# First attention on float16 pairs in 32-row tiles, with unread products at set places

**Trace summary.** The page is one execution under the profiler, slowest core; times in us unless marked ns, Lnnn a source line. Parts: engine busy times, 40 slices in busy tenths (PEclk is TensorE's granted clock), DMA queues, the critical chain, the costliest instruction groups (busy, mean ns, idle before and its releaser), DMA issues. The chain is left out here.

```text
span 955.6 us, 19582 instructions
## 1 busy us (share of the span) xinstructions
PE 876.2 (92%) x7334; PEld 465.2 (49%) x7334; DVE 731.0 (76%) x1675; ACT 601.4 (63%) x1230; POOL 173.4 (18%) x131
## 2 busy tenths in 40 slices
PE   3999889999999999999998887899999999998797
PEld 2344433344344334345544443566666666665444
DVE  7857877788888888735457876699899899898655
ACT  5534323566666667674635645798888888887264
POOL 4010130023432451400002530000000000000154
PEclk9999979999999999999999999899999999999999
DMA  5020342542552451011210100578878777777101
GB/s 122 1 89 3 109 120 51 96 71 61 107 94 57 92 97 42 13 68 47 88 45 0 45 1 1 97 140 123 139 128 147 126 142 131 135 137 133 24 1 45
DMA packets 176918, 75.60 MB, mean 79 GB/s; under 512 B 154648, under 2 KB 172744, under 8 KB 175304
## 3 DMA queue, kind: packets, MB, share of 16 engines
q1 hardware_dynamic: 176824, 74.36, 39.2%
HBM read 30.53 MB, written 5.85 MB: 38 GB/s over the span
## 5 line engine op out<-in xcount | busy, mean ns | idle before, releaser
L1025 ACT ACTIVATE PT<-bank 128x512 f32<-128x512 f32 (+2 forms) x320 | 154.4, 559 | 101.5 <-PE bank L1436 81.6
L1927 DVE CUSTOM_DVE_ANT_0 bank<-bank,stripS 128x128 f32<-128x128 f32 (+1 forms) x224 | 130.0, 605 | 28.0 <-PE bank L1360 27.0
L1631 PE MATMUL pair<-KH,QH 128*128 128x512 f16 (+3 forms) x576 | 116.1, 329 | 10.3 <-ACT P L1106 8.8
L1674 PE MATMUL bank<-PT,VH 128*128 128x128 f16 x1728 | 118.4, 220 | 3.5 <-DMA PT<-PS 3.4
L1674 PEld LDWEIGHTS bank<-PT,VH 128*128 128x128 f16 x1728 | 104.9, 99 | 20.7 <-DMA PT<-PS 4.9
L2091 DVE SCALAR_TENSOR_TENSOR PS<-P,rec,PS 128x1024 f16<-128x1024 f32 (+7 forms) x128 | 103.6, 810 | 13.8 <-ACT PS L1126 10.2
L1360 PE MATMUL bank<-KT,QT 96*128 96x512 bf16 (+2 forms) x336 | 103.0, 331 | 10.4 <-DVE MX L1927 8.5
L782 POOL TENSOR_TENSOR rstd<-veps,mhalf 128x4 f32<-128x4 f32 x12 | 12.3, 1022 | 518.5 <-DVE veps L1781 518.5
L1126 ACT ACTIVATE PS<-P,rec 128x1024 f16<-128x1024 f32 (+7 forms) x128 | 98.0, 766 | 7.2 <-DMA PT<-PS 3.6
L2066 DVE TENSOR_REDUCE mx<-pair 128x1 f32<-128x1024 f32 (+7 forms) x128 | 96.2, 752 | 7.4 <-PE pair L1633 5.4
L1417 PE MATMUL bank<-QT,KT 128*128 128x512 bf16 (+3 forms) x384 | 96.8, 327 | 3.0 <-ACT PT L1025 2.1
(11 more groups left out here) (186 smaller groups left out, 1623.7 us busy)
## 6 DMA issues: line engine op xcount, KB each, us to landing
KT<-qk_dram SPq DMA_DIRECT2D x21, 192.0 KB
stripS<-band_rows SPq DMA_DIRECT2D x28, 128.0 KB, 2.1
qk_dram<-parts SPq DMA_DIRECT2D x12, 256.0 KB, 2.2
stripT<-seq_dram SPq DMA_DIRECT2D x27, 88.0 KB, 8.4
q_raw<-w_gu SPq DMA_DIRECT2D x4, 512.0 KB, 10.5
w_raw<-w_dense SPq DMA_DIRECT2D x2, 1024.0 KB, 6.8
w_raw<-w_q SPq DMA_DIRECT2D x2, 1024.0 KB, 4.8
PT<-PS SPq DMA_TRANSPOSE x128, 3.7
```

The lines of the kernel that those rows point to most:

```text
L1025: act.activation(PT[:, n % 4, hs[0]:hs[-1] + 1, 0:ni], src, ACT.Exp).then_inc(s["s2_exp"], 1)
L1631: ins = pe.matmul(out, QH1[:, h % 2, l, P * ib:P * (ib + 1)], KH1[:, r, h // (H1 // GR), HALF * c:HALF * c + nj], start=(i == 0), stop=(i ...
L1674: ins = pe.matmul(to, VH1[:, l, jb, DH * grp:DH * (grp + 1)], turned_block(m, r, jb), start=(jb == 0 and i == 0), stop=(jb == nb - 1 and i ...
L1927: dve.tensor_tensor_reduce(out, out, stripS[:, h, HALF - nj:HALF], 1.0, LOWEST, ALU.add, ALU.max, mx).then_inc(s["s1_max"], 1)
```

**Starting point.**

| | before |
|---|---|
| median of 3 runs | 957.79 us (956.9 to 959.02) |
| the profiled execution | 957.63 us, span 955.6 us |
| PE busy | 876.2 us (92%) |
| DVE busy | 731.0 us (76%) |
| ACT busy | 601.4 us (63%) |

**Task.**

```python
q = _apply_rope((hidden_states @ Wq.T).reshape(B, S, H, D), cos, sin)   # H = 32, D = 8, S = 1024
k = _apply_rope((hidden_states @ Wk.T).reshape(B, S, H, D), cos, sin)
v = (hidden_states @ Wv.T).reshape(B, S, H, D)
...
scores = jnp.einsum('bhid,bhjd->bhij', q, k) * scale
bias = jnp.where(in_band, learnable_bias[:, jnp.clip(diag, 0, MAX_BIAS_LENGTH - 1)], 0.0)
scores = jnp.where(causal[None, None], scores + bias[None], -jnp.inf)
m = jnp.maximum(jnp.max(scores, axis=-1), off)
p = jnp.exp(scores - m[..., None])
denom = jnp.sum(p, axis=-1) + jnp.exp(off - m)
out = jnp.einsum('bhij,bhjd->bhid', p, v) / denom[..., None]
...
x = x + 0.5 * _L0_ffn_ref(_layernorm(x), ...)
x = x + _L0_attn_ref(_layernorm(x), ...)      # the change acts here
x = x + 0.5 * _L0_ffn_ref(_layernorm(x), ...)
x = x + 0.5 * _L1_ffn_ref(_layernorm(x), ...)
x = x + _L1_attn_ref(_layernorm(x), ...)
x = x + 0.5 * _L1_ffn_ref(_layernorm(x), ...)
```

**Modification.** Queries and keys are split into two float16 parts, high and low, and a contraction has 24 rows (high x high, low x high, high x low) plus two for the maximum in the second look. Head h of a group lies on partitions 32h to 32h+25, and products of two neighbouring heads stand next to each other in PE's order. The second look writes a pair of banks for two heads, and one exponential reads both. `keep_clock` products are added at units 0, 4 and 5 of each group. The value product of a unit 512 wide is cut into two halves with a first-look product between them. Two rounding steps of the split go, and the groups from 2 on are loaded in one go.

```diff
-TWO_ONES = struct.unpack("f", struct.pack("I", 0x3F803F80))[0]
+TWO_ONES = struct.unpack("f", struct.pack("I", 0x3C003C00))[0]
...
-QK_ROWS = 72
+QK_ROWS = 3 * D0
...
-        KT3 = z("KT3", [P, 3, GH, S], BF16)
-        QT0 = z("QT0", [P, GH, S], BF16)
+        K4 = z("K4", [P, NG, S], F16)
+        Q4 = z("Q4", [P, NG, S], F16)
...
+        PART_OF_ROW = ((0, 1, 0), (0, 0, 1))
+        SCORE_ROWS = QK_ROWS + 2
+
+        def head_rows(tile, g, h, rows, lo, n):
+            return tile[32 * h:32 * h + rows, g, lo:lo + n]
...
-        LOOK1 += [(g, h, k) for g in range(1, NG) for lo, hi in ((0, 4), (4, N1)) for h in range(GH) for k in range(lo, hi)]
+        LOOK_ORDER = ((0, 3, 1, 2), tuple(range(4, N1)))
+        LOOK1 += [(g, h, k) for g in range(1, NG) for order in LOOK_ORDER
+                  for h0 in range(0, GH, 2) for k in order for h in (h0, h0 + 1)]
...
-        LEAD, LEAD_FIRST, EARLY_PAIRS = 0, 6, 14
+        N2 = 2 * NU
+        LEAD, LEAD_FIRST, EARLY_PAIRS = 0, 6, 16
...
+        FIRST_TILES = 2 * 4
+        FILL = {0: 2, 4: 4, 5: 2}
+
+        def score_pair(i2):
+            return pair[2 if i2 < FIRST_TILES else 1 + i2 % 2]
...
-        RING_BANKS = (0, 1, 5)
+        RING_BANKS = (0, 1, 6)
...
-                for q, done in enumerate(("p_hi", "p_mid")):
+                for q, done in enumerate(("p_hi", "p_lo_d")):
...
             maxima_rows(0, 0)
-            load_group(1)
+            load_heads(1, 2, slice(0, S), qk_in[1])
+            load_heads(2, NG, slice(0, S), qk_in[2])
             for g in range(NG):
                 maxima_rows(g, 1)
-                if g + 2 < NG:
-                    load_group(g + 2)
...
-                    for u in (2 * half, 2 * half + 1):
-                        act.wait_ge(s["p_r1"], u + 1)
-                        copy(parts[:, u, 1, :, :], rt[:, u, :, :]).then_inc(s["p_mid"], 1)
...
-                pe.matmul(ring_bank(use)[:, 0:nj], queries(g)[0:ROWS, h, P * ib:P * (ib + 1)], KT3[0:ROWS, g % 3, h, j0:j0 + nj],
+                pe.matmul(ring_bank(use)[:, 0:nj], head_rows(Q4, g, h, QK_ROWS, P * ib, P), head_rows(K4, g, h, QK_ROWS, j0, nj),
                           start=True, stop=True).then_inc(s["s1"], 1)
...
-            def look2(g, u, k):
+            def look2(g, u, p):
...
-                    keep_clock(score_bank(i2), 12)
+                    keep_clock(score_pair(i2)[:, 0:HALF], 12)
+                elif u in FILL and p == 0 and i2 > FIRST_TILES:
+                    pe.wait_ge(s["s2_exp"], i2 - 1)
+                    keep_clock(score_pair(i2)[:, 0:HALF], FILL[u])
...
+                for j in range(2):
+                    h = 2 * p + j
+                    ins = pe.matmul(score_pair(i2)[:, HALF * j:HALF * j + ni], head_rows(K4, g, h, SCORE_ROWS, P * jb, P),
+                                    head_rows(Q4, g, h, SCORE_ROWS, i0, ni), start=True, stop=True, skip_group_check=True)
...
-                for h in range(GH):
-                    ins = pe.matmul(bank[ACC][32 * h:32 * (h + 1), i0 - HALF * half:i0 - HALF * half + ni], V32[:, g % 2, jb, h, :],
-                                    PT[:, n % 4, h, 0:ni], start=(jb == 0), stop=True, skip_group_check=True)
-                ins.then_inc(s["pv"], 1)
+                cuts = [(0, ni // 2), (ni // 2, ni)] if look and ni == HALF else [(0, ni)]
+                for lo, hi in cuts:
+                    for h in range(GH):
+                        ins = pe.matmul(bank[ACC][32 * h:32 * (h + 1), i0 - HALF * half + lo:i0 - HALF * half + hi], V32[:, g % 2, jb, h, :],
+                                        PT[:, n % 4, h, lo:hi], start=(jb == 0 and lo == 0), stop=True, skip_group_check=True)
+                    if hi == ni:
+                        ins.then_inc(s["pv"], 1)
+                    if lo == 0:
+                        for i in look:
+                            look1(i)
...
                         look2_bands(0, u, p)
+                        keep_clock(bank[6], 3)
...
-                        tiles = len(score_tiles(u))
-                        for k in range(tiles):
-                            look2(g, u, k)
-                            for i in ahead[k - 1:k] if k else []:
+                        for p in range(2):
+                            look2(g, u, p)
+                            for i in ahead[p:p + 1]:
                                 look1(i)
-                        look2_bands(g, u)
-                        values(NU * g + u - 1)
-                        for i in ahead[tiles - 1:]:
+                            look2_bands(g, u, p)
+                        values(NU * g + u - 1, ahead[2:3])
+                        for i in ahead[3:]:
                             look1(i)
...
-                def rest(u):
-                    dve.wait_ge(s["p_hi"], u + 1)
-                    dve.tensor_tensor(rt[:, u, :, :], rt[:, u, :, :], parts[:, u, 0, :, :], ALU.subtract).then_inc(s["p_r1"], 1)
```

More of the change, by code:

```diff
@@ L177, in build @@
         identb = keep("identb", [P, P], BF16)
+        identh = keep("identh", [P, P], F16)
         flipb = keep("flipb", [ROWS, STRIP_ROWS], BF16)
@@ L241, in build @@
         z = Zone(zone_z)
-        MT3 = z("MT3", [3 * GH, 2, S], BF16)
+        MTR = z("MTR", [2 * GH, 2, HALF], F16)
+        z.at = zone_z + 4096
         oS = z("oS", [P, S], F32)
         zone_kt = z.at
-        KT3 = z("KT3", [P, 3, GH, S], BF16)
-        QT0 = z("QT0", [P, GH, S], BF16)
+        K4 = z("K4", [P, NG, S], F16)
+        Q4 = z("Q4", [P, NG, S], F16)
         zone_v = z.at
@@ L256, in build @@
         stripT = z("stripT", [ROWS, 2, GH, STRIP], BF16)
-        M3 = z("M3", [P, TB, GH, 3], BF16)
-        mt = [z(f"mt{i}", [P, TB, GH], F32) for i in range(3)]
+        M2 = z("M2", [P, TB, GH, 2], F16)
+        mt = [z(f"mt{i}", [P, TB, GH], F32) for i in range(2)]
         EO = z("EO", [P, 2, TB, GH], F32)
@@ L279, in build @@
         rs = z("rs", [P, 2, HALF], F32)
[L280 removed]
+        parts = z("parts", [P, 4, 2, 2, HALF], F16)
         assert z.at <= 229344, z.at
[L282 to L284 removed]
         wa_raw = Zone(zone_z)("wa_raw", [P, KT, 4 * D], F32)
[L286 removed]
+        z = Zone(ln_zone + 8192)
         WQK = z("WQK", [P, 2, KT, 2, D], F16)
         WV = z("WV", [P, 2, KT, D], F16)
[L289 removed]
+        assert z.at <= ln_zone + 16384
         rope = Zone(zone_v)("rope", [P, 2, S], F32)
[L291 to L294 removed]
+        qk_dram = nc.dram_tensor("qk_dram", (2, 3, D0, H0, S), F16, kind="Internal").ap()
+        PART_OF_ROW = ((0, 1, 0), (0, 0, 1))
+        SCORE_ROWS = QK_ROWS + 2
+        def head_rows(tile, g, h, rows, lo, n):
+            return tile[32 * h:32 * h + rows, g, lo:lo + n]
         EXP_BLOCKS, PT_BLOCKS = 18, 24
@@ L344, in build @@
         AT_SUMS, AT_BACK, AT_ADD, AT_STATS, AT_APPLY, AT_TURN = MT + 3, MT + 4, MT + 4, MT + 5, MT + 6, MT + 7
-        OUT_BANKS = [5, 0, 2, 3]
+        OUT_BANKS = [6, 0, 2, 3]
         QUANT_AT = {5: (0, 1), 6: (2,), 7: (3,), 8: (4,), 9: (5,)}
@@ L393, in build, with half_ends @@
         LOOK1 = [(0, h + i, k) for h, k in PAIRS for i in range(2)]
-        LOOK1 += [(g, h, k) for g in range(1, NG) for lo, hi in ((0, 4), (4, N1)) for h in range(GH) for k in range(lo, hi)]
+        LOOK_ORDER = ((0, 3, 1, 2), tuple(range(4, N1)))
+        LOOK1 += [(g, h, k) for g in range(1, NG) for order in LOOK_ORDER
+                  for h0 in range(0, GH, 2) for k in order for h in (h0, h0 + 1)]
+        def half_ends(g):
+            return (LOOK_ORDER[0][-1] if g else 3, N1 - 1)
         at_look1 = {t: i for i, t in enumerate(LOOK1)}
@@ L401, in half_done @@
         def half_done(g, half):
-            return at_look1[(g, GH - 1, (3, N1 - 1)[half])] + 1
+            return at_look1[(g, GH - 1, half_ends(g)[half])] + 1
         UNITS2 = [(half, jb) for half in range(2) for jb in range(4 * half + 4)]
@@ L441, in band_of, with at_s2 @@
             return min(2 * P - at, ni), at
[L443 to L451, removed]
+        def at_s2(g, u, p):
+            return N2 * g + 2 * u + p
+        FIRST_TILES = 2 * 4
+        FILL = {0: 2, 4: 4, 5: 2}
+        def score_pair(i2):
+            return pair[2 if i2 < FIRST_TILES else 1 + i2 % 2]
         def pair_of(n):
@@ L487, in wait_ring @@
                     eng.wait_ge(s["on"], 2 * n + h + 1)
-        M_OPS = 6
+        M_OPS = 4
         UNITS = ((1, 0), (0, 0), (1, 1), (0, 1))
@@ L668, in write_part, with load_heads @@
                 side, half = UNITS[u]
[L669 to L693, removed]
+                for a in range(3):
+                    if PART_OF_ROW[side][a] == q:
+                        dst = qk_dram[side, a, :, :, HALF * half:HALF * (half + 1)].rearrange("(b d) h t -> (d h) b t", b=2)
+                        sp.dma_start(dst, parts[:, u, q, :, :]).then_inc(qk_out[half], 16)
+            def load_heads(first, last, cols, done):
+                for h in range(GH):
+                    for side, tile in enumerate((Q4, K4)):
```

(112 more changed lines are left out.)

32 lines of the change are left out of this document (9 added, 23 removed).

**Forecast.** PE bounds the attention before, DVE after, at 31 us a group with waiting. Seven groups save 21 us, the part before the attention 4, the last group 2: 957.8 - 27 = 931 us, 80% range 913 to 953.

**Outcome.** The kernel now needs 12.9% more time.

The kernel after takes 1080.54 us (median of 4 runs, 1079.18 to 1084.41) against 957.54 us for the one before (median of 4): a ratio of 1.1289, 95% interval 1.1256 to 1.1322. It is 12.9% slower.

What follows compares the result with a forecast made beforehand.

Steps and rivals of the forecast that it cites:

- that the clock holds: Through the whole kernel: every duration was taken at full clock, with nothing put in for a loss.
- the strongest way to the other side: Attention, products on few rows: clock at half over a third of it (75 us), 981 us; chance of slower 0.12.
- The unread products at set places: Attention: eight unread products of 512 columns a group add 1.7 us of PE time, roughly 0.2 us each.
- The overlap term: Attention: neighbouring heads' score products overlap on PE, a third off, some 55 us over the window, 8 us a group.
- DVE becomes the bound: Attention: PE comes down to about 28 us a group, so DVE at 29 us a group becomes the bound.
- Ahead of the attention: Chain to the score rows: two of four rounding steps go, about half of that in series, 4 us saved.
- the last group: Last group of the attention, with no first look beside it: about 2 us saved.

**Why the prediction was wrong.**

**Outcome.** I forecast 931 us, 27 us faster; the kernel takes 1080.5 us, 123 us slower. The main cause is TensorE's clock. Score products on 24 or 26 of 128 rows do not hold it: from 175 to about 525 us the granted clock is 0.50 to 0.57, the lower of its two levels (1.2 GHz in place of 2.4) apart from four short rises, and the stage between the first and the last turn of the outputs (the transposes of the attention's result) grows from 261.0 to 383.5 us. Two runs show that the rows do it, from both sides. The kernel before, with nothing changed but the rows of its score products (24 and 26 in place of 96 and 128), falls to half clock and takes 1120.2 us in place of 956.6. The changed kernel, with its products put back on all 128 rows and nothing else moved but a clearing of the padding, has a clock of 0.994 and takes 981.1 us.

**The step that failed: that the clock holds.** The sum of 931 us took every duration at full clock and put nothing in for a loss. The prediction named such a loss as the strongest way to the other side: half clock over a third of the attention, 981 us, at a chance of 12%. The mechanism was named rightly, and both its chance and its reach were mis-sized: the half clock holds through nearly the whole stage, not a third of it. Its price was set too high: 50 us for 75 us of half clock, where some 350 us of it cost about 119 us (below).

PE's busy time does not tell that the clock is lost: PE is busy 24.3 to 25.0 of every 25 us at half clock, against 23.1 to 24.2 at full clock before. With all heads on one set of rows, so that no two score products overlap and PE is busier still, the clock stays at 0.50 to 0.57 too (1177.0 us). The Trainium skill, "TensorE: Matmul & The Clock Gate", section "What's actually happening", says that the throttle is set by how busy the PE has been recently; by PE's busy time the trace disagrees, and the measurement decides: here PE was busy throughout with products on few rows, and the clock stayed down.

**The unread products at set places** (full 128-row products whose results nobody reads, eight a group of four heads) were to keep the clock. Behind four in a row the clock rose from 0.50 to 1.00 in four groups of the six in which it was down, and was lost again within about 4 us as products on few rows followed; in two groups of the same order it did not rise, and why was not found. Eight a group are too few to hold it. With two at every unit (26 a group) the mean clock is 0.949 and the time 1020.9 us; with four (48 a group) 0.983 and 1025.4 us. I priced them at 0.2 us each, and 306 more of them added 63.8 us, 0.21 each, where the clock was nearly whole in both runs. The price was right; their count was short. I counted eight in each of seven groups, 56, and the change issues 30 more for the first group.

**The overlap term: mis-sized.** I took 8 us a group off PE, as a third off all score products, those of the first look (for each row's maximum) and of the second (for the exponential). (A third of the 182.5 us that I had added up would be 61 us and 9 a group, not the 55 and 8 that I wrote.) With 48 unread products a group, the clock nearly whole and the same order, the kernel on 32-row tiles is 1044.9 - 1025.35 = 19.6 us faster than the one on all rows, 21.3 us if each is set against the kernel before on its own chip: about 3 us a group. Where the clock was 1.00 in both, a second-look product of 512 columns held PE for 0.16 us in place of 0.30, but a first-look product for 0.33 in place of 0.36. So overlap came where products of different heads follow each other, and hardly to the first look, where many products stand singly between band or value products. At half clock the overlap is worth more: the kernel with all heads on one set of rows takes 96.5 us longer. The Trainium skill, "TensorE: Matmul & The Clock Gate", Part 3, gives 3.07 times for four 32-row tiles at once; the nearest here are four second-look products that held PE for 0.40 us together, where four products of 128 rows took 1.03 us, 2.6 times. The Trainium skill, the same page, section "Why this matters for your kernels", says that one 32-row product takes as long as one of 128 rows; the trace agrees (384 ns for 512 columns on 96 rows before, 382 to 384 ns on 24 and 26 rows at full clock in the run with 48 unread products a group).

**That DVE becomes the bound: not borne out.** I had PE at 28 us a group and DVE at 29. With 26 unread products a group, from 175 to 275 us, where that run held a clock of 1.00, PE is busy 96.4 of 100 us and DVE 81.4, and 128 first-look products run there, 48 to a group, so that a group takes 37.5 us: 36 us of PE and 30.5 of DVE. Less the 18 further unread products at 0.21 us, PE would be at about 32 us, an estimate: above DVE, but not by much.

**The sum with the clock whole.** All rows, changed order: 981.1 against 958.3 us for the kernel before on the same chip, +22.7. The change issues 86 more unread products (414 more products in all, 328 of them from cutting value products in two); at 0.21 us, 86 are 18 us of this. Less the 19.6 us of overlap, the change would stand at about 958.3 + 22.7 - 19.6 = 961 us, an estimate from single runs, good to a few us, in which the clock was not quite the same. So even with its clock the change would have gained nothing, and the lost clock is some 1080.5 - 961 = 119 us of the 123. The 931 us failed twice: on the clock by about 119 us, and on all else together, overlap and unread products above all, by about 30.

**Ahead of the attention: not settled.** I expected 4 us from two rounding steps fewer. The first turn of the outputs starts at 173.4 in place of 177.0 us, 3.6 us earlier. Part of this is clock, 0.93 in place of 0.73 from 125 to 150 us; in the four further kernels that share this part of the change and kept nearly all of their clock until then, it starts at 175.1 to 176.1 us, 1 to 2 us earlier than before, though they have a few more unread products ahead of it, or no overlap. Nor were the cuts of the value products tried alone, nor the last group, for which I had 2 us.

**What to carry to other kernels.**

When a change puts products on fewer rows of the array, price it at both clocks first: the cheapest test is to cut the rows in the old kernel and touch nothing else, and to read the granted clock, not PE's busy share. Unread full-array products can buy the clock back, but each costs time (0.21 us for 512 columns), so weigh what it takes to hold the clock against what the packing saves; here 40 more a group cost 64 us, three times the 20 us that overlap was worth. Count on overlap of row tiles only where products on different rows stand next to each other in the order.

**What the runs showed of the hardware that was not expected.**

A busy PE at half clock can stay there for hundreds of microseconds: 24.3 to 25.0 of every 25 us busy, clock 0.50 to 0.57 from 175 to 525 us, in the changed kernel; with the heads all on one set of rows, and in the kernel before with its rows cut, whole stretches of 25 us stood at 0.50 with PE busy throughout. Held that way the clock drags along what is not short of rows: a value product of 256 columns took 386 ns at full clock (48 unread products a group, 176 to 375 us) and 631 ns in the changed kernel (200 to 500 us).

The answer to unread products is not even. Four in a row lifted the clock in four of six groups of the changed kernel and in two not; 26 a group held 1.00 for the first 100 us, then fell to 0.61 and 0.50 in single stretches of 25 us, with the same order in every group. What tells a held stretch from a lost one was not found. Nor was it tried how many rows between 26 and 96 hold the clock.
